# Eight places for rows of k, the copy of x behind the halves, low halves of experts in two, pairs from tile 7, two drains

## The chip, the cores and the metric

The kernel runs on one core of one Trainium2 chip. Five engines work side by side, each through its own instructions in order, and wait for each other with semaphores: PE (TensorE, matrix products; PEld is its loading of weights), DVE (VectorE), ACT (ScalarE), POOL (GpSimd) and SP (SyncE). Here SP and POOL issue the transfers: SP the plain loads and the transposes, POOL the gathers, the stores and the transfers that add to what stands in memory. SBUF is the core's memory on chip, PSUM (eight banks) is where PE writes.

The metric is the device time of one execution in microseconds (us). Three runs of the kernel before gave 331.15, 335.1 and 337.42 us, median 335.1 us.

## The reference

`x` holds 2048 tokens of 256 numbers, in two batches of 1024. What is added to `x` has two parts, both computed from `xn`, the normalized `x`:

```python
def _L0_attn_ref(x, Wqk, bqk, Wv, bv, Wu, bu, Wo, bo, ln_g, ln_b):
    q = x @ Wqk + bqk
    k = x @ Wqk + bqk
    v = silu(x @ Wv + bv)
    u = silu(x @ Wu + bu)
    q = elu(_heads(q))
    kh = elu(_heads(k))
    vh = _heads(v)
    kv = einsum('bhnd,bhne->bhde', kh, vh)
    out = einsum('bhnd,bhde->bhne', q, kv)
    ...
    out = _layernorm(out, ln_g, ln_b)
    out = u * out
    return out @ Wo + bo

def _L0_ffn_ref(x, gate_w, w1, w2, w3):
    scores = einsum('ti,ei->te', xt, gate_w)
    probs = softmax(scores, axis=-1)
    expert_weights, expert_indices = top_k(probs, 2)
    expert_weights = expert_weights / expert_weights.sum(axis=-1, keepdims=True)
    x1 = silu(einsum('ti,eoi->teo', xt, w1))
    x3 = einsum('ti,eoi->teo', xt, w3)
    expert_outs_all = einsum('teo,eio->tei', x1 * x3, w2)
    ...

xn = _layernorm(x, axis=-1)
x = x + _L0_attn_ref(xn, ...) + _L0_ffn_ref(xn, ...)
```

There are 8 experts with 512 hidden numbers, and every token goes to the two with the highest scores.

## The kernel before

All products are made from pairs of 16-bit numbers: a 32-bit value is split into a high half (its 16-bit rounding) and a low half (the rest), and each product is the sum of three passes, high by high, high by low and low by high.

**Front part.** The tokens lie in 16 tiles of 128 rows. They are normalized, split and transposed by PE into `xT`. From the scores DVE works out two experts for each token and a slot for each choice; slots are grouped by expert in tiles of 128, so there are `ST` = 39 expert tiles, the last three of them spare. POOL stores the split rows to a tensor in device memory, `halves` (L400), and gathers from there the rows of the first eight expert tiles (L408, `gather`), then issues the copy of `x` to `out` (L415), onto which later transfers add.

Then come 16 steps of k, one for each token tile. For step t, PE makes q, k and v of the tile (`qv`, L1015; q and k are the same product); ACT applies the exponential and the tanh (`exps`, L506 and L508); DVE finishes elu and silu (`maps`, L703 and L710); ACT makes the high half of k in `krow` (`halves`, L517) and a 32-bit copy (L519); DVE makes the low half in `krow` (`k_lo`, L721); PE adds the step to the two kv blocks (`kv`, L1047). `kv32`, the working rows, has four places, and so has `krow`. When four steps stand in `krow`, SP transposes them into `kT` (`transpose_k`, L318), which takes over the place of `xT`; `halves` of the steps 4, 8 and 12 waits for the transpose of the group before (semaphore `kT_done`). SP's list is: the loads of x, the attention weights, all eight experts (`wexp`, 1.5 MB each, L312), the transposes of the first four expert tiles of x (`load_x`, L325, each waits for its gather), the four transposes of k, and then the other tiles of x, each when its gather has landed and its place is free.

**Experts' weights.** The raw 32-bit weights of expert e are split in place: ACT makes the high half (`hi`, L492, one instruction of 128x3072), DVE the low half (`expert_lo`, L696, one of 128x3072). Each overwrites the raw weights of expert e - 1, so `hi(e)` waits for `expert_lo(e - 1)`. Experts 0, 1 and 2 are split in the front part, the others behind expert tiles 0, 2, 4, 5 and 6 (`LATE`).

**The loop over expert tiles.** In iteration t PE makes the two hidden products of tile t (`hidden`, L1125; 48 matmuls) and the output product of tile t - 2 (`down`, L1140; 12 matmuls). ACT applies silu (L563) and makes the high half of the hidden rows (`h_hi`, L568), DVE multiplies (`h_mul`, L892) and makes the low half (`h_lo`, L897); ACT scales the output by its gate (`y_out`, L575). POOL gathers the rows of tile t + 8 and adds the output of tile t to `out` with an indirect transfer (`add_expert`, L431). An add waits for the add two tiles earlier, and the first tile of an expert waits for all adds of the experts before it (`added_before`, read at L422). Tile t below 8 waits until its expert's halves are made (`need`); tile 8 waits for all experts.

**The pairs.** The rest of the attention part, for eight pairs of token tiles, is laid into this loop. The pair p starts at iteration `PAIR_AT[p]` = 5, 8, ..., 26 with `q_kv` (PE, L1155) and `center` (DVE, L906, the layernorm's statistics), `n_rows` and `n_lo`; the gates of u follow one iteration later; two iterations later come `turn` (PE, L1167), `y_norm` (ACT), `z_mul` and `z_lo` (DVE); three iterations later `project` (PE, L1178) and `finish` (DVE, L938). `turn` of a pair waits for `finish` of the pair before, since both use bank `ps_c0`.

**The drains.** POOL adds the finished pairs to `out` in four drains of two pairs, before the adds of tiles 12, 18, 24 and 30 (`FIN_AFTER`, `add_attention`, L440): it waits until all adds so far have landed, issues the two transfers, and waits until these have landed.

Of the kernel before, what the change touches and what calls it, by code (L numbers as in the profile page):

```python
# [27 lines left out]
F16 = mybir.dt.float16  # L28
# [50 lines left out]
def build(nc, x, wattn, wexp, params, bias_rows, out):  # L79
    ctx = ExitStack()  # L80
    with ctx:
# [79 lines left out]
        krow = view(area, 2048, [CH, 2 * D], F16)  # L161
# [80 lines left out]
        kT_done = sem("kT_done")  # L242
# [59 lines left out]
        def _(sp):  # L302
# [8 lines left out]
            for e in range(E):  # L311
                sp.dma_start(raw(e), wexp[e]).then_inc(raw_loaded[e], 16)  # L312

            def transpose_k(g):
# [4 lines left out]
                                       krow[:, :, :].rearrange("p t d -> p (t d)")).then_inc(kT_done, 16)  # L319
# [8 lines left out]
            for g in range(TT // CH):  # L328
                transpose_k(g)
# [7 lines left out]
        def _(pool):  # L337
# [64 lines left out]

            def gather(t):
# [48 lines left out]
        def _(act):  # L452
# [58 lines left out]
            def halves(t):  # L511

                r = t % CH
                if t >= CH:
                    act.wait_ge(kT_done, 16 * (t // CH))
                act.wait_ge(kv32_ready, 2 * (t + 1))
                a.activation(krow[:, r, 0:D], kv32[r][:, 0:D], ACT.Copy, bias=-SCALE  # L517
# [25 lines left out]
            for t in range(CH, TT):  # L543
# [40 lines left out]
            def n_hi(p):  # L584
                act.wait_ge(n_ready, 2 * (p + 1))
                if p == 0:
                    act.wait_ge(kT_done, 16 * (TT // CH))
# [14 lines left out]
            for t in range(ST + 2):  # L602
# [14 lines left out]
                if t in LATE:  # L617
                    hi(LATE[t])

        @block.vector  # L620
        def _(dve):
# [95 lines left out]
            def k_lo(t):  # L717
# [3 lines left out]
                v.tensor_tensor(krow[:, r, D:2 * D], kv32[r][:, 0:D], krow[:, r, 0:D],  # L721
                                ALU.subtract).then_inc(kl_ready, 1)

            words = [3072, 2064]
            homes = (area, stage)
# [29 lines left out]
            words[0] = 3072  # L755
# [77 lines left out]
            expert_lo(0)  # L833
# [396 lines left out]
```

## Time and profile before

| what | value |
|---|---|
| median of three runs | 335.1 us |
| the profiled execution, its own time | 334.41 us |
| its span | 332.7 us |
| mean granted clock of TensorE | 0.907 of full speed |
| PE busy | 251.0 us (75%) |
| DVE busy | 194.3 us (58%) |
| ACT busy | 152.0 us (46%) |
| POOL busy | 144.7 us (43%) |
| the chain that ended last, by engine | PE 37%, DMA 21%, DVE 15%, issue 11%, ACT 8% |

The profile is one execution. "Busy" counts only time in instructions that compute or issue transfers from POOL; an engine that waits for a semaphore is idle, and the view of its waits names what it waited for. A timeline gives start, duration, engine, line, operation and tiles (out<-in, buffer numbers left out), and in brackets how long the engine was idle before and what released it. The time from issue to landing of a transfer is given by line.

### The profile page before, as it was taken

What the parts mean: (1) busy time and instruction counts of PE and PEld (TensorE: products, weight loads), DVE (VectorE), ACT (ScalarE), POOL (GpSimd) and SP (SyncE); (2) the same over time, 40 slices, a digit from 0 to 9 for tenths busy, and PEclk for the clock granted to TensorE, in tenths of its full rate; (3) what the DMA queues carried; (4) which work ended last, traced back from release to release, by engine and by line L of the source; (5) the groups of instructions that cost most, each with busy time, mean ns of one, the idle gap of its engine ahead of it and who ended that gap; (6) DMA issues with size and microseconds to landing.
All of it is one profiled execution on the core that took longest, in us unless ns stands there. A gap on an engine that the chain in (4) does not pass through costs nothing.

```text
span 332.7 us, 8352 instructions
## 1 busy us (share of the span) xinstructions
PE 251.0 (75%) x3092; PEld 215.8 (65%) x3092; DVE 194.3 (58%) x474; ACT 152.0 (46%) x287; POOL 144.7 (43%) x130
## 2 busy tenths in 40 slices
PE   0239989608774899818599999999999998998500
PEld 0127576303344888708599999999999998897400
DVE  4897899207373365675877785868768633233100
ACT  2968355019365345646453635455264632333200
POOL 5382207500000105735546452686285528562572
PEclk9999899957987699967799999999999999999955
DMA  6999972950303411522236466387579355665352
GB/s 207 421 427 425 416 274 74 307 189 0 63 2 63 96 34 35 80 49 49 34 65 98 78 101 97 54 112 112 79 109 109 62 80 84 94 96 83 42 67 34
DMA packets 43659, 40.72 MB, mean 122 GB/s; under 512 B 31330, under 2 KB 40546, under 8 KB 42436
## 3 DMA queue, kind: packets, MB, share of 16 engines
q0 software_dynamic: 10400, 17.10, 30.2%
q1 hardware_dynamic: 33220, 23.09, 23.9%
q8 instruction: 26, 0.43, 0.5%
q14 instruction: 13, 0.11, 0.1%
HBM read 23.12 MB, written 11.94 MB: 105 GB/s over the span
## 4 chain that ended last, share of the span: by engine, by line
PE 37%; DMA 21%; DVE 15%; issue 11%; ACT 8%; POOLq 3%; POOL 2%; SPq 1%; ACTq 0%; DVEq 0%
PE bank L1125 21%; PE bank L1140 10%; DMA xT<-area 6%; ACT regions L492 6%; DMA halves<-xrow 4%; DVE regions L696 4%; PE bank L1178 3%; DMA xrow<-halves,from_row 3%; DMA area<-x 3%; POOLq L422 3%; DVE un L662 2%; DMA out<-un 2%; DMA out<-xrow,to_row 2%; PE bank L1047 1%; DMA regions<-xrow 1%
## 5 line engine op out<-in xcount | busy, mean ns | idle before, releaser
L1125 PE MATMUL bank<-regions 128*128 128x128 f16 x1872 | 116.4, 224 | 12.2 <-DVE regions L696 5.6
L1125 PEld LDWEIGHTS bank<-regions 128*128 x1872 | 111.8, 101 | 15.5 <-issue 15.1
L431 POOL DMA_INDIRECT out<-xrow,to_row x39 | 69.0, 1769 | 86.0 <-issue 55.3
L408 POOL DMA_INDIRECT xrow<-halves,from_row x39 | 45.0, 1154 | 70.8 <-DVE gates L886 48.3
L568 ACT ACTIVATE regions<-regions 128x512 f16<-128x512 f32 x39 | 24.6, 630 | 88.3 <-DVE regions L892 53.9
L1140 PE MATMUL bank<-regions 128*128 x468 | 57.3, 273 | 0.2 <-DVE regions L897 0.2
L1140 PEld LDWEIGHTS bank<-regions 128*128 128x128 f16 x468 | 44.5, 98 | 5.1 <-DVE regions L897 0.5
L897 DVE TENSOR_TENSOR regions<-regions 128x512 f16<-128x512 f32 x39 | 26.9, 691 | 32.5 <-ACT regions L568 32.5
L696 DVE SCALAR_TENSOR_TENSOR regions<-regions 128x3072 f16<-128x3072 f32 x8 | 26.9, 3358 | 15.7 <-ACT regions L492 15.7
L892 DVE SCALAR_TENSOR_TENSOR regions<-bank,regions 128x512 f32<-128x512 f32 x39 | 26.8, 688 | 12.1 <-PE bank L1125 11.7
L563 ACT ACTIVATE regions<-bank 128x512 f32<-128x512 f32 x39 | 23.1, 593 | 12.6 <-PE bank L1125 12.5
L1015 PE MATMUL bank<-wa,xT 128*128 128x512 f16 x96 | 27.4, 428 | 0.0
L1047 PE MATMUL bank<-area 128*128 128x128 f32 x64 | 13.3, 346 | 17.5 <-ACT area L519 15.0
L1047 PEld LDWEIGHTS bank<-area 128*128 128x128 f32 x64 | 11.7, 243 | 21.7 <-ACT area L519 20.1
L492 ACT ACTIVATE regions<-regions 128x3072 f16<-128x3072 f32 x8 | 22.0, 2752 | 0.0
L978 PE MATMUL bank<-ident,xrow 128*128 128x128 f16 x64 | 9.2, 296 | 16.6 <-POOL xrow L386 15.8
L517 ACT ACTIVATE area<-area 128x256 f16<-128x256 f32 x16 | 6.7, 418 | 30.8 <-DMA xT<-area 25.3
L721 DVE TENSOR_TENSOR area<-area 128x256 f16<-128x256 f32 x16 | 6.5, 420 | 22.9 <-ACT area L519 22.9
L575 ACT ACTIVATE xrow<-bank,gates 128x256 f32<-128x256 f32 x39 | 17.9, 458 | 1.5 <-PE bank L1140 1.5
L1015 PEld LDWEIGHTS bank<-wa,xT 128*128 128x128 f16 x96 | 8.8, 105 | 13.8 <-issue 7.8
L978 PEld LDWEIGHTS bank<-ident,xrow 128*128 128x128 f16 x64 | 5.4, 126 | 18.2 <-issue 10.4
L886 DVE SCALAR_TENSOR_TENSOR gates<-xrow,second_choice 128x1 f32<-128x1 f32 x39 | 8.1, 213 | 14.1 <-DMA xrow<-halves,from_row 14.1
(147 smaller groups left out, 302.1 us busy)
## 6 DMA issues: line engine op xcount, KB each, us to landing
regions<-wexp SPq DMA_DIRECT2D x8, 1536.0 KB, 23.1
halves<-xrow POOLq DMA_DIRECT2D x2, 1032.0 KB, 12.1
out<-un POOLq DMA_DIRECT2D x8, 256.0 KB, 5.3
area<-x SPq DMA_DIRECT2D x2, 768.0 KB, 7.8
regions<-wattn SPq DMA_DIRECT2D x1, 1032.0 KB, 10.9
xrow<-halves,from_row POOLq DMA_INDIRECT x39, 3.5
regions<-xrow SPq DMA_TRANSPOSE x39, 3.2
out<-xrow,to_row POOLq DMA_INDIRECT x39, 4.0
```

The lines of the kernel that those rows point to most:

```text
L408: g.indirect_dma_start(grow[t % GX], None, halves, bass.IndirectOffsetOnAxis(ap=from_row[:, t:t + 1], axis=0)).then_inc(gathered[t % GX], 16)
L431: g.indirect_dma_start(out, bass.IndirectOffsetOnAxis(ap=to_row[:, t:t + 1], axis=0), ysb[t % RING], None, compute_op=ALU.add).then_inc(y_ ...
L492: a.activation(w16[:, e, 0, :], raw(e), ACT.Copy, scale=SCALE).then_inc(w_hi, 1)
L563: a.activation(sh[t % 2], ps_a[t % 2][:], ACT.Silu, scale=1.0 / SCALE).then_inc(s_ready, 1)
L568: a.activation(hT[t % 2][:, 0, :], sh[t % 2], ACT.Copy).then_inc(hh_ready, 1)
L696: v.scalar_tensor_tensor(w16[:, e, 1, :], raw(e), SCALE, w16[:, e, 0, :], ALU.mult, ALU.subtract).then_inc(w_lo, 1)
L892: v.scalar_tensor_tensor(sh[t % 2], ps_b[t % 2][:], 1.0 / SCALE, sh[t % 2], ALU.mult, ALU.mult).then_inc(h_ready, 1)
L897: v.tensor_tensor(hT[t % 2][:, 1, :], sh[t % 2], hT[t % 2][:, 0, :], ALU.subtract).then_inc(hl_ready, 1)
L1015: last = mm(ps_qv[r][:], xT[:, t, KD * d + k, :], wa16[:, w, k * AC + WQ:k * AC + WQ + 2 * D], start=False, stop=(k == KD - 1 and n == 2))
L1047: last = mm(ps_kv[c][:, 0:P], kv32[r][:, c * P:(c + 1) * P], kv32[r][:, D + c * P:D + (c + 1) * P], start=start, stop=stop, skip_group_che ...
L1125: last = mm(banks[t % 2][:, c * P:(c + 1) * P], block_of(e, w, at, P), xg[t % XG][:, KD * d + k, :], start=(k == 0 and n == 0), stop=(k == ...
L1140: last = mm(ps_y[t % 2][:, 0:D], hT[t % 2][:, d, c * P:(c + 1) * P], block_of(e, w, at, D), start=(c == 0 and n == 0), stop=(c == IC - 1 a ...
```

## The change

- `krow` has eight places (`KR`) for steps of k, so `halves(t)` waits for the transpose of the group that stood there eight steps before. `kT_done` becomes two semaphores, one for even groups and one for odd.
- The scratch words of the routing rows on DVE move from `area` to `stage`, since `krow` now covers their place.
- POOL issues the copy of `x` to `out` right behind the two stores of `halves`, ahead of the first eight gathers.
- SP loads experts 0 to 5 at once; expert 6 behind the second transpose of k, expert 7 behind the third.
- `expert_lo` makes half of a low half (128x1536) at a time; `w_lo` counts these, so `need` is doubled. On ACT the high halves of experts 1 to 4 come in the front part and those of 5 to 7 behind tiles 0, 2 and 4; on DVE the low halves of experts 0 to 3 and half of 4 come in the front part and the other seven behind tiles 0 to 6. DVE takes the low rows of the first four steps of k, four more steps and four halves of experts before the end of the routing rows.
- `PAIR_AT` = 7, 9, ..., 21. `turn` of a pair and `q_kv` of the next then stand in the same iteration, `project` and `finish` in the one behind.
- There are two drains of four pairs, before the adds of tiles 17 and 25.

```diff
-FRONT = 3
-LATE = {0: 3, 2: 4, 4: 5, 5: 6, 6: 7}
+KR = 2 * CH
+EARLY = 6
+LO_COLS = WCOLS // 2
+LATE_HI = {0: 5, 2: 6, 4: 7}
+LATE_LO = {0: (4, 1), 1: (5, 0), 2: (5, 1), 3: (6, 0), 4: (6, 1), 5: (7, 0), 6: (7, 1)}
...
-PAIR_AT = [5 + 3 * p for p in range(NP)]
-FIN_AFTER = {PAIR_AT[2 * i + 1] + 4: (2 * i, 2 * i + 2) for i in range(NP // 2)}
+PAIR_AT = [7 + 2 * p for p in range(NP)]
+FIN_AFTER = {PAIR_AT[4 * i + 3] + 4: (4 * i, 4 * i + 4) for i in range(NP // 4)}
...
-        krow = view(area, 2048, [CH, 2 * D], F16)
+        krow = view(area, 2048, [KR, 2 * D], F16)
...
-            for e in range(E):
+            def load_expert(e):
                 sp.dma_start(raw(e), wexp[e]).then_inc(raw_loaded[e], 16)
+            for e in range(EARLY):
+                load_expert(e)
...
             for t in range(XG):
                 load_x(t)
-            for g in range(TT // CH):
-                transpose_k(g)
+            transpose_k(0)
+            transpose_k(1)
+            load_expert(6)
+            transpose_k(2)
+            load_expert(7)
+            transpose_k(3)
...
+            g.dma_start(out[0:TOKENS, :].rearrange("(p t) d -> p (t d)", p=P),
+                        x.rearrange("(p t) d -> p (t d)", p=P)).then_inc(y_added[0], 16)
...
             for t in range(GX):
                 gather(t)
-            g.dma_start(out[0:TOKENS, :].rearrange("(p t) d -> p (t d)", p=P),
-                        x.rearrange("(p t) d -> p (t d)", p=P)).then_inc(y_added[0], 16)
...
-                wait(act, w_lo, e)
+                wait(act, w_lo, 2 * e - 1)
...
-                if t >= CH:
-                    act.wait_ge(kT_done, 16 * (t // CH))
+                if t >= KR:
+                    act.wait_ge(kT_done[t // CH % 2], 16 * (t // KR))
...
-                if t == CH + 1:
-                    hi(1)
-                if t == TB + 2:
-                    hi(2)
-                if t == TB + 1:
+                if t in (5, 8, 11, 14):
+                    hi((t - 2) // 3)
+                if t == 13:
                     kv_halves(0)
...
-            def expert_lo(e):
+            def expert_lo(e, half):
+
+                at = half * LO_COLS
                 dve.wait_ge(w_hi, e + 1)
-                v.scalar_tensor_tensor(w16[:, e, 1, :], raw(e), SCALE,
-                                       w16[:, e, 0, :], ALU.mult, ALU.subtract).then_inc(w_lo, 1)
+                v.scalar_tensor_tensor(w16[:, e, 1, at:at + LO_COLS], raw(e)[:, at:at + LO_COLS], SCALE,
+                                       w16[:, e, 0, at:at + LO_COLS], ALU.mult, ALU.subtract).then_inc(w_lo, 1)
...
-            expert_lo(0)
             for t in range(CH):
                 k_lo(t)
+            expert_lo(0, 0)
+            for t in range(CH, KR + 1):
+                maps(t)
+                if t > CH:
+                    k_lo(t - 1)
+                if t == CH:
+                    expert_lo(0, 1)
+                if t in (6, 7):
+                    expert_lo(1, t - 6)
...
-                pe.wait_ge(w_lo, E)
+                pe.wait_ge(w_lo, 2 * E)
```

The remaining edits are of the same kinds: the other calls of `expert_lo` in the later steps and tiles, and the waits on both `kT_done` semaphores.

**SP, from the first expert load on.** Before: the loads of experts (L312), the first four tiles of x (L325), the transposes of k (L318), the other tiles of x.

```order
L312 DMA regions<-wexp 128x3072 x8
L325 DMA_TRANSPOSE regions<-xrow 128x4x128 x4
L318 DMA_TRANSPOSE xT<-area 128x16x128 x4
L325 DMA_TRANSPOSE regions<-xrow 128x4x128 x35
L81 UNCONDITIONAL_BRANCH
```

Of the change, the same stretch (L315, L331 and L323 are these lines there):

```order
L315 DMA regions<-wexp 128x3072 x6
L331 DMA_TRANSPOSE regions<-xrow 128x4x128 x4
L323 DMA_TRANSPOSE xT<-area 128x16x128 x2
L315 DMA regions<-wexp 128x3072
L323 DMA_TRANSPOSE xT<-area 128x16x128
L315 DMA regions<-wexp 128x3072
L323 DMA_TRANSPOSE xT<-area 128x16x128
L331 DMA_TRANSPOSE regions<-xrow 128x4x128 x35
```

Two expert loads moved between the transposes of k; the tiles of x stay behind all of them.

**POOL, from the stores of `halves` to the first add.** Before: the stores (L400), the gathers (L408), the copy of x (L415), the fill of spare rows (L418), the next gather.

```order
L400 DMA halves<-xrow 128x8x258 x2
L408 DMA xrow<-halves,from_row 128x258 x8
L415 DMA out<-x 32x16384
L418 DMA out<-o_bias 128x4x256
L408 DMA xrow<-halves,from_row 128x258
```

Of the change (L410, L421, L413, L429):

```order
L410 DMA halves<-xrow 128x8x258 x2
L413 DMA out<-x 32x16384
L421 DMA xrow<-halves,from_row 128x258 x8
L429 DMA out<-o_bias 128x4x256
L421 DMA xrow<-halves,from_row 128x258
```

The copy moved ahead of the eight gathers in POOL's queue.

**DVE, from step 3 of k on.** Before: `maps(3)` (L703, L710), the low half of expert 0 (`expert_lo`, L696), the low rows of steps 0 to 3 (`k_lo`, L721), and the first of the twelve routing rows, which end in `added_before`.

```order
L703 SCALAR_TENSOR_TENSOR area<-area,bank 128x256
L710 SCALAR_TENSOR_TENSOR area<-area,bank 128x256
L696 SCALAR_TENSOR_TENSOR regions<-regions 128x3072
L721 TENSOR_TENSOR area<-area 128x256 x4
L837 TENSOR_TENSOR regions<-regions 128x8
L838 TENSOR_TENSOR area<-regions,tile_no 128x273
L840 TENSOR_REDUCE area<-area 128x39
```

Of the change (`maps` L715 and L722, `k_lo` L733, `expert_lo` L708):

```order
L715 SCALAR_TENSOR_TENSOR area<-area,bank 128x256
L722 SCALAR_TENSOR_TENSOR area<-area,bank 128x256
L733 TENSOR_TENSOR area<-area 128x256 x4
L708 SCALAR_TENSOR_TENSOR regions<-regions 128x1536
L715 SCALAR_TENSOR_TENSOR area<-area,bank 128x256
L722 SCALAR_TENSOR_TENSOR area<-area,bank 128x256
L708 SCALAR_TENSOR_TENSOR regions<-regions 128x1536
```

The low rows of the first four steps now come ahead of the expert, half an expert stands between steps, and the routing rows come only behind step 8.

## Rows read from the trace of the kernel before

**Rows 1.** Waits of ACT: us in total, times, longest us.

```profile
ACT area L517 <- DMA xT<-area: 25.3, 3, 17.0
```

**Rows 2.** Timeline of ACT: start, duration, line, operation, tiles, [idle before <-releaser].

```profile
73.33 0.42 ACT L517 ACTIVATE area<-area 128x256 f16<-128x256 f32 x1 [16.96 <-DMA xT<-area]
...
81.48 0.46 ACT L506 ACTIVATE area<-bank,log_scale 128x256 f32<-128x256 f32 x1
...
82.71 0.47 ACT L506 ACTIVATE area<-bank,log_scale 128x256 f32<-128x256 f32 x1
```

**Rows 3.** The four transposes of k, line 318: time from issue to landing.

```profile
DMA to landing us min/median/max: 4.3/4.4/12.4
```

**Rows 4.** List of DMA issues: the copy of x, us to landing.

```profile
out<-x POOLq DMA_DIRECT2D x1, 10.9
```

**Rows 5.** Timeline of PE: tiles 0 and 8, where the idle before is shown.

```profile
109.68 4.75 PE L1125 MATMUL bank<-regions 128*128 128x128 f16 x48 [0.95 <-issue]
...
161.98 4.22 PE L1125 MATMUL bank<-regions 128*128 128x128 f16 x48 [4.99 <-DVE regions L696]
```

**Rows 6.** Page, part 5: busy total, mean ns of one | idle before, releaser.

```profile
L892 DVE SCALAR_TENSOR_TENSOR regions<-bank,regions 128x512 f32<-128x512 f32 x39 | 26.8, 688 | 12.1 <-PE bank L1125 11.7
...
L492 ACT ACTIVATE regions<-regions 128x3072 f16<-128x3072 f32 x8 | 22.0, 2752 | 0.0
```

**Rows 7.** Timeline of DVE in the front part.

```profile
50.48 3.35 DVE L696 SCALAR_TENSOR_TENSOR regions<-regions 128x3072 f16<-128x3072 f32 x1
...
55.08 0.16 DVE L837 TENSOR_TENSOR regions<-regions 128x8 f32<-128x8 f32 x1
...
58.63 0.41 DVE L703 SCALAR_TENSOR_TENSOR area<-area,bank 128x256 f32<-128x256 f32 x1
...
59.29 0.41 DVE L703 SCALAR_TENSOR_TENSOR area<-area,bank 128x256 f32<-128x256 f32 x1
```

**Rows 8.** One stage: us, PE, PEld, DVE, ACT, POOL busy, PEclk, DMA, GB/s.

```profile
162.00:264.00 102.00, 101.91 (x1476) 97.91 (x1477) 75.26 (x212) 51.43 (x99) 55.51 (x43) 0.99 0.59 88
```

**Rows 9.** Timeline of PE: two q_kv three tiles apart.

```profile
205.88 0.83 PE L1155 MATMUL bank<-kv,xT 128*128 128x128 f16 x12
...
220.28 0.39 PE L1155 MATMUL bank<-kv,xT 128*128 128x128 f16 x4
```

**Rows 10.** Timeline of PE: two tiles without a pair, and the last matmuls.

```profile
269.11 2.84 PE L1125 MATMUL bank<-regions 128*128 128x128 f16 x48
...
273.10 2.84 PE L1125 MATMUL bank<-regions 128*128 128x128 f16 x48
...
311.09 1.48 PE L1140 MATMUL bank<-regions 128*128 x12 [0.20 <-DVE regions L897]
```

**Rows 11.** Timeline of POOL: a drain (L440), adds 12 to 14, the last add.

```profile
199.29 2.56 POOL L440 DMA_DIRECT2D out<-un  x2 [1.60 <-issue]
208.15 1.64 POOL L431 DMA_INDIRECT out<-xrow,to_row  x1 [6.30 <-issue]
...
213.54 1.59 POOL L431 DMA_INDIRECT out<-xrow,to_row  x1 [2.40 <-issue]
...
216.75 1.58 POOL L431 DMA_INDIRECT out<-xrow,to_row  x1 [0.31 <-issue]
...
325.19 1.55 POOL L431 DMA_INDIRECT out<-xrow,to_row  x1 [0.35 <-DMA out<-xrow,to_row]
```

**Rows 12.** Line 312, expert loads issued at 8.0 and 8.5; issue to landing.

```profile
L312 SPq DMA_DIRECT2D regions<-wexp x2: 443/564/684, 8.0 to 8.5; - x2
...
DMA to landing us min/median/max: 24.7/26.3/27.9
```

**Rows 13.** Page, part 6: DMA issues, count, KB each, median us to landing.

```profile
halves<-xrow POOLq DMA_DIRECT2D x2, 1032.0 KB, 12.1
...
xrow<-halves,from_row POOLq DMA_INDIRECT x39, 3.5
regions<-xrow SPq DMA_TRANSPOSE x39, 3.2
```

More of the change, by code:

```diff
@@ L241, in build @@
         kl_ready = sem("kl_ready")
-        kT_done = sem("kT_done")
+        kT_done = [sem(f"kT_done{i}") for i in range(2)]
         kv_mm = sem("kv_mm")
@@ L318, in transpose_k @@
                 sp.dma_start_transpose(kT[:, CH * g:CH * (g + 1), :, :].rearrange("p t c i -> p (t c) i"),
-                                       krow[:, :, :].rearrange("p t d -> p (t d)")).then_inc(kT_done, 16)
+                                       krow[:, g % 2 * CH:(g % 2 + 1) * CH, :].rearrange("p t d -> p (t d)")
+                                       ).then_inc(kT_done[g % 2], 16)
             def load_x(t):
@@ L513, in halves @@
                 r = t % CH
-                if t >= CH:
-                    act.wait_ge(kT_done, 16 * (t // CH))
+                if t >= KR:
+                    act.wait_ge(kT_done[t // CH % 2], 16 * (t // KR))
                 act.wait_ge(kv32_ready, 2 * (t + 1))
-                a.activation(krow[:, r, 0:D], kv32[r][:, 0:D], ACT.Copy, bias=-SCALE
+                a.activation(krow[:, t % KR, 0:D], kv32[r][:, 0:D], ACT.Copy, bias=-SCALE
                              ).then_inc(kh_ready, 1)
@@ L586, in n_hi @@
                 if p == 0:
-                    act.wait_ge(kT_done, 16 * (TT // CH))
+                    for turned in kT_done:
+                        act.wait_ge(turned, 8 * (TT // CH))
                 wait(act, nT_done, p)
@@ L720, in k_lo @@
                 dve.wait_ge(kh_ready, 2 * (t + 1))
-                v.tensor_tensor(krow[:, r, D:2 * D], kv32[r][:, 0:D], krow[:, r, 0:D],
+                v.tensor_tensor(krow[:, t % KR, D:2 * D], kv32[r][:, 0:D], krow[:, t % KR, 0:D],
                                 ALU.subtract).then_inc(kl_ready, 1)
-            words = [3072, 2064]
-            homes = (area, stage)
+            words = [0, 2064]
+            homes = (stage, stage)
             def tmp(home, shape, dt=F32):
@@ L754, in _ @@
             used, vacant = [tmp(1, [ST]) for _ in range(2)]
-            words[0] = 3072
+            words[0] = 1248
             expf, expb = [tmp(0, [ST, E - 1]) for _ in range(2)]
@@ L841, in _ @@
             chain(v.tensor_copy(tile_expert[:], expn))
-            chain(v.tensor_scalar(need[:], expn, 1.0, None, ALU.add))
+            chain(v.tensor_scalar(need[:], expn, 2.0, 2.0, ALU.mult, ALU.add))
             chain(v.tensor_tensor(expb, expf, end[:, 0:E - 1].unsqueeze(1).broadcast_to([P, ST, E - 1]), ALU.mult))
@@ L865, in kv_lo @@
                                 kv16[:, b, 0, :], ALU.subtract).then_inc(kv_ready, 1)
[L867 removed]
+            for t in range(KR + 1, TT):
                 maps(t)
[L869 to L873 removed]
+                k_lo(t - 1)
+                if t in (9, 10):
+                    expert_lo(2, t - 9)
+                if t == 11:
                     kv_blocks(0)
+                if t in (12, 13):
+                    expert_lo(3, t - 12)
+                if t == 14:
                     kv_lo(0)
[L876 to L877 removed]
             k_lo(TT - 1)
@@ L903, in center @@
                 if p == 0:
-                    dve.wait_ge(kT_done, 16 * (TT // CH))
+                    for turned in kT_done:
+                        dve.wait_ge(turned, 8 * (TT // CH))
                 for j in range(2):
@@ L1110, in hidden @@
                 if t < E:
-                    have = pe.value_load(need[0:1, t:t + 1], min_val=1, max_val=E)
+                    have = pe.value_load(need[0:1, t:t + 1], min_val=2, max_val=2 * E)
                     pe.wait_ge(w_lo, have)
                 elif t == E:
-                    pe.wait_ge(w_lo, E)
+                    pe.wait_ge(w_lo, 2 * E)
                 pe.wait_ge(xg_loaded[t % XG], 16 * (t // XG + 1))
@@ L1148, in q_kv @@
                 if p == 0:
-                    pe.wait_ge(kT_done, 16 * (TT // CH))
+                    for turned in kT_done:
+                        pe.wait_ge(turned, 8 * (TT // CH))
                     pe.wait_ge(kv_ready, BATCHES)
```

17 lines of the change are left out of this document (5 added, 12 removed).

## The prediction

> **What bounds the kernel now.** I read the chain of waits first, then each engine's timeline, and found four stretches with four different bounds. All times are microseconds of the profiled execution, whose span is 332.7 and whose time is 334.4; the 1.7 around the span is added at the end. The median of the runs shown, 335.1, is 0.2% above that.
>
> *Front, up to tile 0 at 109.7.* From 50 on, ACT, DVE and PE work through 16 steps of k. `krow` holds four steps, so the halves of steps 4, 8 and 12 wait for a transpose of k that SP issues. In the waits of ACT this is 25.3 in three waits [rows 1]; the first, 16.96, ends at 73.33 [rows 2]. That transpose landed after 12.4, where the median of the four is 4.4 [rows 3]. The copy of x to `out` ran beside it, 10.9 from issue to landing [rows 4].
>
> *Tiles 0 to 7.* Tile 0 starts at 109.68, tile 8 at 161.98 [rows 5]: 52.3, and tile 8 began after a wait of 4.99 for L696. The high half of an expert (L492, ACT, 2.75) and its low half (L696, DVE, 3.35) stand behind each other, and `h_mul` (L892) queues behind L696 on DVE [rows 6, 7].
>
> *Tiles 8 to 32.* PE is busy 101.9 of 102 [rows 8]. Two `q_kv`, three tiles apart, start 14.40 apart [rows 9]; two tiles without a pair, 3.99 [rows 10]. So a pair costs PE 14.40 - 3 x 3.99 = 2.43.
>
> *The end.* The last matmul ends at 312.6 [rows 10], and the last add is issued only at 325.2 [rows 11], 7.5 before the span's end. POOL is late since it drains the adds four times. A drain of two pairs costs it 1.60 + 2.56 + 6.30 - 0.30 = 10.2 (waiting for the adds, two issues, waiting for their landing, less the usual gap). An add with a gather otherwise takes 3.2 (213.54 to 216.75). The first tile of an expert waits for the add before it to land: 5.4 (208.15 to 213.54). Without a gather an add takes 1.55 and a gap of 0.35 [rows 11].
>
> **Eight places for k, the copy, two late experts.** Step 8 now waits for the first transpose of k and step 12 for the second, four steps later than before. The 25.3 falls away if the first has landed when ACT comes to step 8. One step of `exps` and `halves` is 1.23 on ACT (81.48 to 82.71) [rows 2]. From 51 on, four steps (4.9) and two high halves (5.5) stand ahead of step 8: 61 without any wait, and about 69 by my estimate with the u rows and what ACT waits for on DVE and PE.
> When is the transpose there? The sixth expert load landed at 8.5 + 27.9 = 36.4 [rows 12]. The last two are moved behind transposes of k, so the store of the halves has the engines to itself. It took 12.1 beside those loads [rows 13]; alone I take 7, between 12.1 and half of it, landing near 44.5. Then the copy, at most 10.9, so by 55.4. The first eight gathers stand behind it on POOL's queue; a gather lands in 3.5, a transposed x tile in 3.2 [rows 13]. SP issues four of these, then the first transpose of k, which lands in 4.4: near 63 where they overlap, 76 where none does. I take 63, since the copy is already counted at what it cost beside other transfers. Cost on the path: 0, at most 7.
> Here a row shows contention, and a rule would make it order. The first transpose of k shared the engines with the copy and took 8 longer than the median [rows 3, 4]. The Trainium skill ("DMA: Bandwidth & Descriptors", section Queues, rings and completion order) says that on each DMA engine "descriptors are consumed in ring order", so by it the gathers would wait out the copy that is now put ahead of them. No row shows a gather behind a large transfer. By the row alone the copy is free here; by the rule it costs up to the 7 just bounded, the first rival below.
> The two moved loads are issued near 66 and 76 and are wanted only after tile 2; queued behind them on SP are the third and fourth transposes of k, not wanted before tile 7, and the x tiles from 4 on, wanted 14 after tile 0.
> The front gains two high halves on ACT: before, experts 1 and 2 stood in it, now 1 to 4: + 5.5. So ACT's sum puts tile 0 at 109.7 - 25.3 + 5.5 = 89.9. DVE might be the bound instead: half a low half is 1.7, and from 50.5 on there are 12 pairs of maps at 0.66 (58.63 to 59.29), 16 low rows of k at 0.33 each (one operation of a map's size), nine halves at 1.7, the route rows 3.55 (55.08 to 58.63) and about 2 for six small kv operations: 7.9 + 5.3 + 15.3 + 3.5 + 2 = 34, ending at 84.5 without waits [rows 7]. I take **90.5**. Bounds: 84.5, and 98 with the 7. Change: -19.2.
>
> **Tiles 0 to 7 after.** Three high halves (tiles 0, 2, 4) and seven low halves, one a tile, each behind that tile's own work. DVE has two operations of 0.69, 1.7 and a gate a tile [rows 6, 7], below 3.99, and a low half no longer follows a high half of the same tile. PE: 8 x 3.99, less two `down` that are not yet due (2 x 1.48), plus a first tile as slow as now (4.75 for 2.84), plus one `q_kv` of 0.83 = 31.7 [rows 5, 9, 10]. Tile 8 still waits for all 16 halves; the last ends about 1.3 after PE is ready. **33**, so tile 8 at 123.5. Bounds: 30, and 52 if everything stays serial. Change: -19.3.
>
> **Pairs every second tile from 7 on.** The same PE work: 31 x 3.99 + 8 x 2.43 - 0.83 + 2 x 1.48 = 145.3, against 150.6 now with its waits. What is new is DVE: 75.3 busy of 102 [rows 8] is 10.6 in 14.4; with one tile less (two operations of 0.69) 9.2 in 2 x 3.99 + 2.43 = 10.4. `turn` now waits for a `finish` one tile old, no longer two. Laid out in order, that `finish` ends some 0.5 before PE needs it. I take 0.2 a pair, 1.6 in all; 0 if ACT is prompt, 1.3 a pair if `finish` is late.
>
> **Two drains.** Four pairs need two more issues of 1.28, so a drain is 12.7, and 15.9 from add to add. The drains stand at slots 17 and 25. PE starts tile 19 at 123.5 + 11 x 3.99 + 5 x 2.63 = 180.6, so add 16 is out at 181.6. From the inputs, experts begin at tiles 4, 9, 13, 18, 23, 28 and 32. Then add 17 comes at 197.5; adds 18 to 24, two of them first tiles, take 2 x 5.4 + 5 x 3.2 to 224.3; the second drain makes add 25 240.2; add 30 comes at 240.2 + 4 x 3.2 + 5.4 = 258.4; the last eight take 7 x 1.9 + 5.4 to 277.1. Plus 7.5 to the span's end: 284.6. A drain of four may land 1 later than one of two, each: 286.5. Meanwhile gather 34 comes behind add 25 and its x tile some 3 late: PE ends near 123.5 + 145.3 + 1.6 + 3 + 1 = 274.5, and that alone would give a span of 283. So POOL ends last, by about 3. Plus 1.7: **288**.
> In sum: -19.2 (front), -19.3 (tiles 0 to 7), +0.4 (tile 8 to the last matmul), -8.1 (after it) = -46.2 from 334.4.
> The scratch words moved to `stage`, the second `kT_done` and the doubled `need` cost nothing: the same operations on the same sizes, beside waits that are over by then.
>
> **Rivals.**
> - *The copy holds the gathers*: the first transpose of k lands at 76 and step 8 waits 7: **295**. For: they share one queue behind 10.9 of transfer. Against: the four x tiles would have to follow one another without overlap.
> - *DVE binds the pairs*: `finish` late by 1.3 a pair: 8 x 1.3 = 10, **298**. For: 9.2 of 10.4 in strict order. Against: its waits on ACT lie beside other work.
> - *Tiles 0 to 7 stay serial in part*: 42 for 33, **297**. For: three high halves still stand before `silu` on ACT. Against: a tile of slack.
> - *The ring frees nothing more*: ACT waits for DVE and PE instead, and tile 0 starts at 100: **297**. For: DVE's 34, with little slack.
> - *Slower*: the copy blocks POOL's queue so long that step 8 waits more than the 46 gained. The first transpose of k would have to land past 69 + 46 = 115, so the copy to last over 60 where it took 10.9: **over 335**.
> - *Better*: no wait for `finish`, x tiles in time, tile 0 at 86: **279**.
>
> **How the numbers follow.** Forecast 0.53 (282 to 294), copy 0.12, DVE 0.11, serial tiles 0.10, ring 0.06, slower 0.04, better 0.04. The likeliest is 288. Two rivals together reach 303; below 278 I see no case. A measurement here tells about 2% from no change, so faster means below 328.4: every case but the slower one, which I split between no change and slower. Faster 0.96, same 0.02, slower 0.02.
>
> **What would show it.** In the profile after: ACT waits under 5 in all for transposes of k; tile 0 starts at 87 to 94, tile 8 30 to 36 later; `q_kv` stand 10.4 to 10.9 apart; add 25 comes 15 to 18 after add 24; the last add is issued 1 to 5 after the last matmul. Wrong would be: x tiles 0 to 3 turned later than 62, DVE never idle between pairs, or PE idle over 5 before tiles 33 to 38.

## The result, and the profile after

The changed kernel takes 321.0 us (median of four runs, 319.6 to 324.1); the kernel before, beside it on the same chip, 334.8 (331.2 to 337.4). The ratio is 0.962, 95% interval 0.957 to 0.968: faster by 3.8%, where 288 was forecast, 294 ended the forecast's own range, and two rivals together reached 303. A run more than 1.5% above the fastest of its kernel counts as slow and is left out of the times below (one each in runs 8 and 11). The profiled execution is one of 321.4, with a span of 319.6 and a mean granted clock of TensorE of 0.933.

By the four stretches of the prediction (starts of tiles and last matmuls from PE's timelines):

| stretch | before | forecast | after |
|---|---|---|---|
| start to tile 0 | 109.7 | 90.5 | 92.9 |
| tile 0 to tile 8 | 52.3 | 33 | 34.5 |
| tile 8 to the last matmul's end | 150.6 | 151 | 180.3 |
| last matmul to the end of the span | 20.1 | 12.0 | 11.9 |

Three of them came out within 3. The third has all the loss: 29.7 longer than before, 29 over the forecast.

**The front part.** The answer to [rows 1] is the waits of ACT (us in total, times, longest). The list holds no wait of ACT for a transpose of k; its first rows are

```profile
ACT regions L577 <- PE bank L1161: 59.3, 26, 4.6
ACT regions L577 <- DVE regions L912: 28.1, 12, 5.3
ACT regions L572 <- PE bank L1146: 19.4, 23, 3.1
```

All of these belong to the loop over tiles. The answer to [rows 3], the transposes of k (now L323): the first is issued at 59.6, and none of the four takes longer than 6.2.

```profile
L323 SPq DMA_TRANSPOSE xT<-area x4: 1769/1956/3279, 59.6 to 91.2; - x4
...
DMA to landing us min/median/max: 4.2/4.3/6.2
```

PE's timeline for tiles 0 and 8 answers [rows 5]:

```profile
92.90 4.29 PE L1146 MATMUL bank<-regions 128*128 128x128 f16 x48 [1.42 <-issue]
...
123.45 2.84 PE L1146 MATMUL bank<-regions 128*128 128x128 f16 x48 [0.53 <-DVE regions L708]
127.44 2.84 PE L1146 MATMUL bank<-regions 128*128 128x128 f16 x48
```

The row at 123.45 is tile 7: the low halves of experts (L708) now hold up PE by half a microsecond there, where tile 8 had waited 4.99.

**The pairs.** PE's waits from 127 to 250, and the window of six pairs in the form of [rows 8]:

```profile
PE bank L1189 <- DVE un L959: 11.4, 7, 2.2
PE bank L1146 <- issue: 3.9, 8, 0.8
PE bank L1200 <- DVE area L955: 1.9, 1, 1.9
```

```profile
150.60:233.30 82.70, 69.62 (x900) 64.23 (x900) 53.45 (x158) 34.19 (x67) 36.52 (x28) 0.93 0.46 70
```

`turn` (L1189) waits for `finish` (L959) seven times, 1.6 each. The eight `issue` waits are pauses of 0.4 to 0.8, each right behind a `turn`. PE is busy 69.6 of 82.7 and its granted clock is 0.93, where before it was 101.9 of 102 at 0.99. PE's timeline shows both at once:

```profile
147.23 0.83 PE L1177 MATMUL bank<-kv,xT 128*128 128x128 f16 x12
149.59 0.61 PE L1189 MATMUL bank<-ident,area 128*128 128x128 f16 x8 [1.53 <-DVE un L959]
150.63 4.43 PE L1146 MATMUL bank<-regions 128*128 128x128 f16 x48 [0.43 <-issue]
...
161.71 0.83 PE L1177 MATMUL bank<-kv,xT 128*128 128x128 f16 x12
164.07 0.61 PE L1189 MATMUL bank<-ident,area 128*128 128x128 f16 x8 [1.53 <-DVE un L959]
165.11 2.84 PE L1146 MATMUL bank<-regions 128*128 128x128 f16 x48 [0.43 <-issue]
```

The two `q_kv` (L1177), one pair apart, stand 14.5 from each other; 10.4 to 10.9 was forecast. After one wait the 48 matmuls of a tile take 4.43, after the other 2.84: in some periods the granted clock falls behind the pause. From 150.60 to 153.00 it is 0.50, the lower of its two levels (1.2 GHz); from 165.11 to 167.95 it is 1.00 (2.4 GHz). Who is late is read in the timelines of the engines from 160 on, put together here:

```profile
160.40 1.47 PE L1161 MATMUL bank<-regions 128*128 x12
161.71 0.83 PE L1177 MATMUL bank<-kv,xT 128*128 128x128 f16 x12
...
161.97 0.63 ACT L577 ACTIVATE regions<-regions 128x512 f16<-128x512 f32 x1 [2.99 <-PE bank L1161]
...
162.63 0.69 DVE L917 TENSOR_TENSOR regions<-regions 128x512 f16<-128x512 f32 x1 [2.86 <-ACT regions L577]
163.24 0.68 DVE L959 SCALAR_TENSOR_TENSOR un<-bank,o_bias 128x512 f32<-128x512 f32 x1
...
164.07 0.61 PE L1189 MATMUL bank<-ident,area 128*128 128x128 f16 x8 [1.53 <-DVE un L959]
```

`down` (L1161) is PE's last work in an iteration. `h_hi` (L577, ACT) writes the place of the hidden rows that this `down` reads, since there are two places, and so waits for it, 2.99. `h_lo` (L917, DVE) waits for `h_hi`, 2.86. `finish` waits for nothing but stands behind `h_lo` in DVE's queue, and `turn` on PE waits for `finish`. So ACT, DVE and PE go through one step after the other, between two products, `down` and `turn`, that on PE have only `q_kv` between them.

**The end.** POOL's timeline answers [rows 11]: a drain (L451) and the adds around it, and the last add.

```profile
205.34 1.60 POOL L442 DMA_INDIRECT out<-xrow,to_row  x1 [2.12 <-DVE gates L906]
209.55 5.03 POOL L451 DMA_DIRECT2D out<-un  x4 [1.33 <-DMA out<-xrow,to_row]
221.76 1.64 POOL L442 DMA_INDIRECT out<-xrow,to_row  x1 [7.18 <-issue]
...
311.96 1.55 POOL L442 DMA_INDIRECT out<-xrow,to_row  x1 [0.57 <-DMA out<-xrow,to_row]
```

From add 16 to add 17 it is 16.4, from add 24 to add 25 18.3 (255.60 to 273.92), where 15.9 was forecast for both. The last add is issued 4.2 after the last matmul ends (306.28 + 1.48).

### The profile page after: what moved, and what is told of

Read it like the earlier page. It is cut to its first block, busy times and chain, and to the rows that moved or that the text cites. A ratio compares the mean times of both kernels' runs of the same rounds, so it can differ in the third digit from the quotient of the medians.

```text
span 319.6 us, 8358 instructions
## 1 busy us (share of the span) xinstructions
PE 254.5 (80%) x3092; PEld 217.9 (68%) x3092; DVE 193.9 (61%) x482; ACT 152.3 (48%) x287; POOL 137.7 (43%) x130
## 4 chain that ended last, share of the span: by engine, by line
PE 34%; DVE 24%; DMA 15%; issue 11%; ACT 9%; POOLq 3%; POOL 1%; SPq 0%; ACTq 0%; DVEq 0%
PE bank L1146 15%; DMA out<-xrow,to_row 10%; PE bank L1161 7%; PE bank L1200 4%; PE bank L1036 3%; DVE regions L708 3%; ACT regions L503 3%; DMA out<-un 3%; DMA area<-x 3%; ACT regions L577 2%; DVE un L672 2%; DVE regions L917 2%; DVE regions L912 2%; POOLq L433 2%; PE bank L1189 1%
## 5 line engine op out<-in xcount | busy, mean ns | idle before, releaser
L1146 PE MATMUL bank<-regions 128*128 128x128 f16 x1872 | 119.9, 228 | 10.1 <-issue 6.2
L1146 PEld LDWEIGHTS bank<-regions 128*128 x1872 | 115.5, 103 | 14.1 <-issue 13.7
L442 POOL DMA_INDIRECT out<-xrow,to_row x39 | 63.8, 1636 | 98.4 <-DVE gates L906 57.8
L421 POOL DMA_INDIRECT xrow<-halves,from_row x39 | 43.5, 1116 | 55.1 <-DVE gates L906 33.7
L577 ACT ACTIVATE regions<-regions 128x512 f16<-128x512 f32 x39 | 24.6, 630 | 87.4 <-PE bank L1161 59.3
L1161 PE MATMUL bank<-regions 128*128 x468 | 58.5, 276 | 0.2 <-DVE regions L917 0.2
L917 DVE TENSOR_TENSOR regions<-regions 128x512 f16<-128x512 f32 x39 | 27.0, 693 | 50.7 <-ACT regions L577 50.7
L1161 PEld LDWEIGHTS bank<-regions 128*128 128x128 f16 x468 | 45.1, 99 | 5.8 <-DVE regions L917 0.5
L708 DVE SCALAR_TENSOR_TENSOR regions<-regions 128x1536 f16<-128x1536 f32 x16 | 28.0, 1752 | 0.0
L1036 PE MATMUL bank<-wa,xT 128*128 128x512 f16 x96 | 26.1, 413 | 0.0
L999 PE MATMUL bank<-ident,xrow 128*128 128x128 f16 x64 | 9.1, 294 | 16.4 <-POOL xrow L396 15.5
L584 ACT ACTIVATE xrow<-bank,gates 128x256 f32<-128x256 f32 x39 | 17.8, 457 | 1.5 <-PE bank L1161 1.5
L999 PEld LDWEIGHTS bank<-ident,xrow 128*128 128x128 f16 x64 | 5.3, 125 | 18.0 <-issue 10.4
L1068 PEld LDWEIGHTS bank<-area 128*128 128x128 f32 x64 | 10.0, 208 | 10.3 <-issue 5.8
L1068 PE MATMUL bank<-area 128*128 128x128 f32 x64 | 10.6, 298 | 7.7 <-DVE kvm L879 5.0
L1189 PE MATMUL bank<-ident,area 128*128 128x128 f16 x64 | 5.0, 222 | 11.9 <-DVE un L959 11.4
L605 ACT ACTIVATE area<-bank,par 128x256 f32<-128x256 f32 x16 | 8.1, 560 | 12.4 <-PE bank L1189 12.4
## 6 DMA issues: line engine op xcount, KB each, us to landing
regions<-wattn SPq DMA_DIRECT2D x1, 1032.0 KB, 10.6
```

The lines of the kernel that those rows point to most:

```text
L421: g.indirect_dma_start(grow[t % GX], None, halves, bass.IndirectOffsetOnAxis(ap=from_row[:, t:t + 1], axis=0)).then_inc(gathered[t % GX], 16)
L442: g.indirect_dma_start(out, bass.IndirectOffsetOnAxis(ap=to_row[:, t:t + 1], axis=0), ysb[t % RING], None, compute_op=ALU.add).then_inc(y_ ...
L577: a.activation(hT[t % 2][:, 0, :], sh[t % 2], ACT.Copy).then_inc(hh_ready, 1)
L708: v.scalar_tensor_tensor(w16[:, e, 1, at:at + LO_COLS], raw(e)[:, at:at + LO_COLS], SCALE, w16[:, e, 0, at:at + LO_COLS], ALU.mult, ALU.su ...
L917: v.tensor_tensor(hT[t % 2][:, 1, :], sh[t % 2], hT[t % 2][:, 0, :], ALU.subtract).then_inc(hl_ready, 1)
L1036: last = mm(ps_qv[r][:], xT[:, t, KD * d + k, :], wa16[:, w, k * AC + WQ:k * AC + WQ + 2 * D], start=False, stop=(k == KD - 1 and n == 2))
```

## The experiments

Theory A: the pairs are slow because of the order in the queues just read (`turn`, `finish`, `h_lo`, `h_hi`, `down`). Theory B: DVE has too much work for a pair in every two tiles. Theory C: only the place of `finish` behind `h_lo` matters. All runs start from the changed kernel unless said otherwise. Added lines shift the later line numbers by a few.

**1. `finish` ahead of `h_lo` on DVE.**

```diff
+                if phase(t, 3) is not None:
+                    finish(phase(t, 3))
                 h_lo(t)
...
-                if phase(t, 3) is not None:
-                    finish(phase(t, 3))
```

> One edit to the changed kernel: on DVE finish stands ahead of h_lo in its iteration. Theory A (turn waits for finish, which is queued behind h_lo, which waits for h_hi, which waits for down): L1189's waits for L959 fall from 11.4 to under 1.5 in all, q_kv stand 10.4 to 11 apart in place of 12.9 to 14.5, and the time is 292 to 299. Theory B (DVE has too much work for a pair every second tile, 9.2 of 10.4, and PE waits for it wherever finish stands): the period stays above 12.5, the time at 314 to 322.

Measured: 309.9 (308.8 to 310.2), ratio to the kernel before 0.930. PE's waits behind tile 8:

```profile
PE bank L1200 <- DVE area L955: 8.7, 7, 1.9
PE bank L1146 <- DMA regions<-xrow: 4.5, 1, 4.5
```

The time lies between the ranges of the two theories. `turn` waits for `finish` no more; `project` (L1200) waits for `z_lo` (L955) instead, 1.2 each, and a period is 11.75. `h_lo` still ends DVE's iteration after `down`, so `center` starts late, and with it all that leads to `z_lo`: it starts 1.66 behind the start of `q_kv` (173.58 and 171.92), where in run 3 it is 0.87. C is at most half of it: the wait has moved one product on.

**2. A third place for the hidden rows.** `h_hi(t)` then waits for `down(t - 3)`.

```diff
-        hT = [view(stage, 2048 + 512 * r, [2, I], F16) for r in range(2)]
+        hT = [view(stage, 2048 + 512 * r, [2, I], F16) for r in range(2)] + [view(area, 3072, [2, I], F16)]
...
-                wait(act, y_done, t - 1)
+                wait(act, y_done, t - 2)
+                if t == 2:
+                    for turned in kT_done:
+                        act.wait_ge(turned, 8 * (TT // CH))
```

and `hT[t % 3]` for `hT[t % 2]`.

> The changed kernel with three places for the hidden rows (hT) in place of two, so that h_hi of tile t waits for down of tile t-3 and no longer for the down in its own iteration; finish stays behind h_lo. Theory A (the chain down, h_hi, h_lo, finish, turn): the chain is cut at another link, L1189's waits for finish fall under 1.5, the period to 10.4 to 11, the time to 292 to 299, as with finish put first. Theory B (DVE's work): no change, 318 to 322. Theory C (it is the place of finish behind h_lo alone, whatever h_hi waits for): no change either.

Measured: 303.2 (302.9 to 303.8), ratio 0.910. A window and PE's waits behind tile 8:

```profile
150.00:200.00 50.00, 48.66 (x702) 45.67 (x699) 41.90 (x126) 27.69 (x52) 25.05 (x21) 1.00 0.48 73
```

```profile
PE bank L1149 <- DMA regions<-xrow: 4.8, 3, 3.3
PE bank L1203 <- DVE area L958: 3.3, 6, 1.9
...
PE bank L1192 <- DVE un L962: 0.2, 1, 0.2
```

`turn` (here L1192) waits 0.2 in all for `finish`, the granted clock is 1.00 again, and a period is 10.93. This edit takes no work from DVE, so B is out as the main cause. C is out as well: it expected no change, with `finish` still behind `h_lo`. The time is above the 292 to 299 that A expected. The first two pairs still wait (1.93 at `project`), and PE waits 4.8 for tiles of x. What still holds up `project` (L1203) in the later periods is seen from one `q_kv` (L1180) to the next, in rows of PE's and DVE's timelines:

```profile
169.57 0.83 PE L1180 MATMUL bank<-kv,xT 128*128 128x128 f16 x12
170.44 0.76 DVE L930 BATCH_NORM_STATS2 area<-bank 128x6 f32<-128x256 f32 x2 [0.71 <-PE bank L1180]
...
177.13 0.69 DVE L958 TENSOR_TENSOR area<-area 128x512 f16<-128x512 f32 x1
177.87 1.48 PE L1203 MATMUL bank<-wa,area 128*128 128x256 f16 x12 [0.26 <-DVE area L958]
...
180.50 0.83 PE L1180 MATMUL bank<-kv,xT 128*128 128x128 f16 x12
```

DVE begins `center` (L930) once `q_kv` is done, and from there to the end of `z_lo` (L958) it works 7.4 without waiting for another engine.

**3. Both mends.**

> Pairs every second tile with both mends: a third place for the hidden rows and finish ahead of h_lo on DVE. Theory A (only the queue order made the period long): turn and project wait no more, a period is 10.4 to 10.6 where the third place alone gave 10.93, tile 25 comes 2 to 4 earlier and the time is 299 to 302 (the last add moves less than tile 25, since the drains and tiles of x stand behind it). Theory B (DVE has too much work in two tiles and a pair): the period stays at 10.9 or more, with DVE never idle, and the time at 303 or above.

Measured: 302.7 (301.3 to 304.1), ratio 0.903: no difference from run 2. `project` waits 3.7 in seven, 1.8 the first time and 0.3 each time after, and the period stays 10.93. A's 10.4 to 10.6 was wrong, and the 10.9 or more of B came true, though DVE is idle 1.4 in a period. What is left is DVE's stretch from `center` to `z_lo`, which is 7.4 here too (169.53 to 176.91), again without a wait. It starts when `q_kv` is done and ends too late for `project`, so that a period is 10.93 where PE's work alone is 10.4. This much of B holds. Whether another order on DVE would shorten the stretch is not shown.

**4. Pairs every third tile.** `PAIR_AT` = 7, 10, ..., 28; the drains then come before adds 20 and 32.

```diff
-PAIR_AT = [7 + 2 * p for p in range(NP)]
+PAIR_AT = [7 + 3 * p for p in range(NP)]
```

> The changed kernel with a pair every third tile from tile 7 (7, 10, ..., 28), drains of four before adds 20 and 32. Theory A: finish is two tiles old again when turn needs it, waits under 1, q_kv 14.4 apart, last matmul near 279, time 288 to 296. Theory B: the same, as DVE has a tile more for each pair. If the time stays over 310, what costs is neither, but the later drains or the x tiles.

Measured: 295.6 (294.7 to 296.7), ratio 0.888, with one number changed, from which the places of the drains follow, and no work less. PE waits for no `finish`; of its waits for other engines behind tile 8, all that is left is 0.9 and 0.2:

```profile
PE bank L1189 <- DVE area L943: 0.9, 1, 0.9
PE bank L1146 <- issue: 0.8, 2, 0.4
PE bank L1161 <- DVE regions L917: 0.2, 1, 0.2
```

**5. Pairs and drains as before the change, all else changed.** `PAIR_AT` = 5, 8, ..., 26 and four drains of two.

> The changed kernel with pairs and drains of the kernel before (from tile 5, every third, four drains of two). Both theories: the front and tiles 0 to 7 keep their gains (tile 0 near 93, against 109.7; tiles 0 to 7 in 36 to 40, a little more as pair 0 falls among the low halves), the rest takes the 170.7 that it took before: 298 to 306. If it stays at 318 or more, the front's gain is given back elsewhere, and the pairs are not what lost it.

Measured: 302.2 (301.5 to 302.7), ratio 0.906. So the rest of the change was worth 30.8 (the kernel before took 333.0 beside it), and the new pairs and drains on top of it cost about 18 (0.962 against 0.906). Tiles 0 to 7 take 39.7 (94.40 to 134.09), 5.2 more than with pairs from tile 7 on.

**6. The other way round: the kernel before with the new pairs and drains only.**

> The kernel before with the pairs (from tile 7, every second) and the two drains of the change alone. Theory A (the chain down, h_hi, h_lo, finish, turn costs about 28 from tile 8 to tile 25, two drains give back about 8 at the end): tile 0 at 109.7, tile 8 at 156 to 161, PE waits at turn for finish 10 to 12 in all, time 346 to 357. If pairs and drains cost nothing by themselves: 325 to 335.

Measured: 351.2 (349.5 to 353.9), ratio 1.051: slower. The wait is the same, to the tenth, as in the changed kernel (PE's waits from 150 on; L1167 is `turn`, L938 `finish`):

```profile
PE bank L1125 <- DVE regions L696: 12.3, 1, 12.3
PE bank L1167 <- DVE un L938: 11.4, 7, 2.2
```

Tiles 0 to 7 take 48.1 (110.56 to 158.62), 4.2 less than in the kernel before, though the only edit is to pairs and drains.

**7. Four places for k again,** the rest as changed.

> The changed kernel with four places for rows of k again, all else kept. Step 4 of k then waits for the first transpose of k (landed at 65.8 in the changed kernel, while ACT was ready at 55), steps 8 and 12 for the next ones, some 4.3 each. If the ring carried the front's gain: L528's waits for transposes 12 to 22 in all, tile 0 at 102 to 112 in place of 92.9, time 330 to 340. If the copy's place and the late experts carried it: tile 0 stays under 98, time under 326.

Measured: 332.8 (331.7 to 335.1), ratio 0.997 (0.994 to 1.000). ACT waits for transposes of k again, and tile 0 starts at 105.67, where in the changed kernel it is 92.90 (the first row is ACT's wait, the second PE's tiles 0 and 1 together):

```profile
ACT area L529 <- DMA xT<-area: 15.3, 3, 10.4
...
105.67 7.80 PE L1147 MATMUL bank<-regions 128*128 128x128 f16 x96 [0.90 <-issue]
```

The ring carries the gain of the front part: of the 15.3 that ACT waits, 12.8 reach tile 0 and 11.8 the time.

**8. The copy behind the first eight gathers again.**

> The changed kernel with the copy of x behind the first eight gathers again. If the copy's place matters: the first transpose of k takes about 12 again and lands near 72, step 8 waits 3 to 5, time 323 to 326. If the eight places hide it: within 1.5 of the changed kernel. If the gathers were held by the copy in the changed kernel (ring order), x tiles 0 to 3 are now turned 2 to 4 earlier than 52.85.

Measured: 324.5 (321.1 to 325.1), ratio 0.972 (0.968 to 0.976), against 0.962 (0.957 to 0.968): at most a small loss. POOL's timelines of the two, this kernel's first:

```profile
49.00 1.06 POOL L418 DMA_INDIRECT xrow<-halves,from_row  x1 [10.99 <-DVE from_row L836]
...
61.43 0.59 POOL L425 DMA_DIRECT2D out<-x  x1
```

```profile
37.95 0.56 POOL L413 DMA_DIRECT2D out<-x  x1
48.97 1.06 POOL L421 DMA_INDIRECT xrow<-halves,from_row  x1 [10.46 <-DVE from_row L837]
```

The first gather waits for `from_row` from DVE in both, and begins at 49.0 in both. The first tile of x is turned at 51.90 with the copy behind and at 52.85 with it ahead, the fourth at 58.4 and 58.3. With the copy behind the gathers a transpose of k takes 11.9 from issue to landing, and ACT waits 3.2 for it once; with the copy ahead the longest is 6.2. That the copy stretches a transpose beside it is thus shown twice ([rows 3] has 12.4).

**9. All experts loaded at once** (`EARLY` = 8).

> The changed kernel with all eight expert loads issued at once again. The store of the halves lands later (12 for 9.2), the first gather is issued 1 to 3 later than 48.97; the eight places should hide that too: 320 to 323. If the late loads were what kept the front free: tile 0 after 96, time over 324.

Measured: 322.6 (321.0 to 324.3), ratio 0.966: no difference. The stores of `halves` land after 14.9 (median) where the changed kernel has 9.2, and the first gather begins at 53.91, 4.9 later and more than expected; but tile 0 starts at 93.39, only 0.5 later. Holding two loads back was not needed.

**10. The two parts of a low half together again:** those of experts 5, 6 and 7, one right behind the other, behind tiles 2, 4 and 6.

```diff
-LATE_LO = {0: (4, 1), 1: (5, 0), 2: (5, 1), 3: (6, 0), 4: (6, 1), 5: (7, 0), 6: (7, 1)}
+LATE_LO = {0: ((4, 1),), 2: ((5, 0), (5, 1)), 4: ((6, 0), (6, 1)), 6: ((7, 0), (7, 1))}
```

> The changed kernel with the low halves of experts 5, 6 and 7 made whole again, behind tiles 2, 4 and 6 (where before the change one stood behind a tile too), not half behind each of six tiles. Theory (a low half of 3.35 in one piece holds up h_mul on DVE, two of 1.7 don't): tiles 0 to 7 take 37 to 41 instead of 34.5, and the time is 324 to 328. Rival (the gain of the tiles 0 to 7 came from fewer experts being left for them, four and a half high halves moved to the front, and not from the cut): 34 to 36, and 320 to 323.

Measured: 323.7 (322.7 to 327.2), ratio 0.970. Tiles 0 to 7 take 36.7 (94.38 to 131.09), 2.2 more, most of it one wait of 2.4 for L708 before tile 8. This lies between the two expectations: of the 17.8 gained in these tiles the cut explains about 2. Another 4 to 5 come from the pairs, which now start at tile 7 and not at 5 (runs 5 and 6). That four and a half experts are done before tile 0 is left for the other 11, by exclusion.

**11. From run 4: the kv blocks of batch 0 two steps earlier on DVE.** In the front part of the changed kernel PE waits 5.0 for them at step 8 of kv.

```diff
-                if t == 11:
+                if t == 9:
                     kv_blocks(0)
```

> The pairs every third tile of the run before, and the kv blocks of batch 0 (kv_blocks(0) on DVE) made behind step 9's low row instead of step 11's. PE waited 5.0 for them before its step 8 of kv, and DVE idled 2.2, 1.3 and 2.3 in the steps behind, waiting for ACT, which waited for PE. Theory A (in-order queues: one small operation stands too late on DVE): the wait falls under 0.5, tile 0 starts at 88 to 90 instead of 93.7, and the time is 289 to 292, 4 to 6 less than 295.6. Rival (DVE has no slack in the front part: 34 of work from 50.5 on): something else waits as long, tile 0 stays at 92 or later and the time at 294 to 297.

Measured: 290.9 (290.5 to 292.3), ratio 0.870 (0.863 to 0.878), the fastest of all. Tile 0 starts at 89.83 (93.65 in run 4), tile 8 at 124.89, and from 150 to 200 PE never waits:

```profile
150.00:200.00 50.00, 50.00 (x738) 48.06 (x736) 37.17 (x111) 23.71 (x46) 28.51 (x22) 1.00 0.53 86
```

The wait for ACT at that line grew from 2.4 to 5.6, so 3.8 of the 5.0 reached tile 0. The last matmul now ends at 273.1 and the last add is issued at 281.4, 8.3 behind: POOL ends last.

**12. From run 11: drains of five pairs (before add 23) and three (before add 32).**

> As e9, with the drains cut in five pairs (before add 23) and three (before add 32) instead of four before add 20 and four before add 32. In the run with pairs every third tile the last add came some 10 behind the last matmul, after a drain of 3.3 + 5.0 + 6.6. Theory (POOL's queue sets the end): the last drain has one issue of 1.25 and one landing of about 1.2 to 2.4 less, so the end comes 2 to 3.5 earlier than in e9: 286 to 289. Rival (the earlier adds set it, since a drain of five at 23 delays them, and first tiles of experts wait for landings anyway): within 1 of e9.

Measured: 296.9 (295.8 to 298.3), ratio 0.888: 6.1 slower than run 11, which neither side expected. POOL's timelines of run 11 and of this run around the last drain, from add 31 to add 32:

```profile
253.07 1.56 POOL L442 DMA_INDIRECT out<-xrow,to_row  x1 [1.09 <-issue]
257.62 4.99 POOL L451 DMA_DIRECT2D out<-un  x4 [3.00 <-issue]
269.10 1.65 POOL L442 DMA_INDIRECT out<-xrow,to_row  x1 [6.48 <-issue]
```

```profile
257.08 1.56 POOL L442 DMA_INDIRECT out<-xrow,to_row  x1 [0.30 <-issue]
263.29 3.74 POOL L451 DMA_DIRECT2D out<-un  x3 [4.65 <-issue]
274.68 1.66 POOL L442 DMA_INDIRECT out<-xrow,to_row  x1 [7.65 <-issue]
```

The issue is 1.25 shorter, as expected, but the drain waits longer both before (4.65 for 3.00) and behind (7.65 for 6.48): 17.6 from add to add for 16.0. And POOL reaches it 4.0 later: the larger drain stands three adds later, add 23 comes at 229.6 for 226.2, and POOL does not make this up by add 31. No run shows why.

## Why the prediction was wrong

**Right: the front part** (92.9 for 90.5). The 25.3 fell away whole, the first transpose of k was issued at 59.6 and landed 6.2 later, at 65.8, near the forecast 63. In that number there is some luck: the forecast led from the stores of `halves` over the copy's end (55.4) to the gathers, while they in fact waited for `from_row` until 49.0. The 2.4 over the forecast have a cause that it did not name: PE's wait of 5.0 for the kv blocks (run 11 took 3.8 back).

**Right: the copy.** It held the first tile of x by 1 at most and the fourth not at all, as run 8 shows: the gathers wait for `from_row` until 49.0 either way. The Trainium skill's rule ("DMA: Bandwidth & Descriptors", section Queues, rings and completion order), that descriptors of one ring are taken in order, was thus not put to the test here, since the copy is issued 11 ahead of the first gather, about as long as it took before [rows 4]; no run here shows a gather behind a transfer that is known to be in progress.

**Right: tiles 0 to 7** (34.5 for 33). But the cut of the low halves, on which the text leaned, gave only about 2 of the gain (run 10), and a source of 4 to 5 was overlooked: the pair that no longer starts at tile 5 (runs 5 and 6). The longest wait of PE in these tiles before was not for L696 itself but for that pair's `turn`, which waited for its low rows (L922), behind L696 on DVE:

```profile
148.16 1.03 PE L1167 MATMUL bank<-ident,area 128*128 128x128 f16 x8 [7.87 <-DVE area L922]
```

**Right: the end.** The distance from the last matmul to the end of the span came as worked out, and so did the way from add 25 to the last add (38.0 for 36.9). Of the drains the first did (16.4 for 15.9); the second took 18.3, past the 15 to 18 that were to show it.

**Wrong: tile 8 to the last matmul.** The step that failed is "Laid out in order, that `finish` ends some 0.5 before PE needs it. I take 0.2 a pair". Between tiles 8 and 25 (127.44 to 243.84) it was 116.4 for 88.0: 28.4, or 3.6 a pair. I had laid out DVE's operations with their lengths and left out what they wait for: `h_lo`, just ahead of `finish`, waits for ACT, which waits for the `down` that PE has just done. So `turn` waited 1.6 a pair, and two edits that cut this chain at different links (runs 1 and 2) each end that wait. Of the 28.4, waits of PE make 17.9 (11.4 for `finish`, 3.9 of issue, 1.9, 0.5 and 0.2 for others). The rest is PE going slower: in the window of six pairs it was busy 69.6, and at the 10.41 of work that the kernel before shows for a pair and two tiles (2 x 3.99 + 2.43) six would be 62.5. That window's granted clock is 0.93; in runs 2 and 11, where the wait is gone, it is 1.00 from 150 to 200. So by this estimate the lower clock cost about half as much again as the pauses themselves.

The rival "DVE binds the pairs" had the right place and the right wait, but as its reason DVE's work, and 1.3 a pair as its price. Work was not the cause of that wait (run 2); it is what keeps the period half a microsecond above PE's own work once the wait is gone (run 3). The trace of before had shown the wait: ACT's waits there name `h_hi` behind `down`, next to the row quoted in [rows 1]:

```profile
ACT regions L568 <- PE bank L1140: 34.5, 21, 3.4
```

In that kernel it cost nothing, because `turn` came two tiles after the `finish` that it needed. I read it as slack of an engine that is off the path; with one tile between them, it was the path.

**A second miss, smaller.** Without the wait (run 2) a period is 10.93 for 10.6, in the first two pairs PE is busy only 20.0 of 23 (127 to 150) at a granted clock of 0.93, and it waits 4.8 for tiles of x where I had allowed 3. So the forecast 288 was out of reach even with `finish` in time: 303 (run 2). Spreading the same pairs over three tiles each (run 4) was worth 7.6 more than the third place, against the forecast that a denser spacing costs PE only 0.2 a pair.

## What to carry to other kernels

When an edit shortens the distance between a producer and its user, list what stands ahead of the producer in its engine's queue and what each of these waits for, back across the engines, until a step of the waiting engine itself appears; if it does, the distance has to hold the whole round. A wait that the trace shows on an idle engine is the first thing to look for in that list. A denser schedule of the same work gains only what the bounding engine was idle, and here it had been busy 101.9 of 102 [rows 8].

## What was not expected of the hardware

- Pauses of PE of 1.5 before `turn` and 0.4 behind it were followed, in some periods, by 48 matmuls at 4.43 for 2.84, at a granted clock of 0.50 (1.2 GHz) from 150.60 to 153.00; behind the same pauses one period later it stayed at 1.00. The stage's mean fell from 0.99 to 0.93.
- From the last issue of a drain to the next add it took 5.7 to 6.5 with two transfers (the kernel before), 6.5 to 8.4 with four (the changed kernel and run 11), and 7.65 with three and 7.64 with five (run 12). So fewer transfers land only a little sooner, and three took longer here than four did in run 11 (6.48).
